# Node keys of a column pair: a broadcast DMA from a turned copy in DRAM, in place of diagonals and matrix products

**Profiler page.** One profiled execution on the slowest core, in us unless ns is written; L12 is line 12 of the kernel. 1 busy time (PEld: TensorE's weight loads), 2 busy tenths in 40 slices (PEclk: granted clock), 3 DMA queues, 4 the chain that ended last, 5 costly groups with the idle time before them and its releaser, 6 DMA issues. The chain is left out here.

```text
span 8111.3 us, 76349 instructions
## 1 busy us (share of the span) xinstructions
PE 3774.6 (47%) x17813; PEld 2996.6 (37%) x17813; DVE 4929.6 (61%) x14338; ACT 3205.1 (40%) x6852; POOL 5168.8 (64%) x4203
## 2 busy tenths in 40 slices
PE   0088830688588757471000175778856466000000
PEld 0077720577466645351000142357745455000000
DVE  4344559454487667587858664466658577554444
ACT  0033310233255422353337533578845477111223
POOL 5767766577578775646758586501147473887787
PEclk9999965899899978695555587889988778555555
DMA  7745469554499877577958786889957566555555
GB/s 283 269 74 79 78 173 352 76 79 79 78 333 352 308 251 274 180 206 255 328 206 256 209 326 229 226 290 332 336 199 283 205 200 188 208 211 185 189 173 150
DMA packets 697734, 1765.56 MB, mean 218 GB/s; under 512 B 156099, under 2 KB 311076, under 8 KB 688326
## 3 DMA queue, kind: packets, MB, share of 16 engines
q1 hardware_dynamic: 464454, 1235.34, 43.8%
q0 software_dynamic: 232832, 525.34, 25.4%
HBM read 947.37 MB, written 814.80 MB: 217 GB/s over the span
## 5 line engine op out<-in xcount | busy, mean ns | idle before, releaser
L1993 POOL DMA_INDIRECT n_g<-GSUMS,k_runrow x784 | 927.7, 1183 | 280.5 <-issue 235.9
L861 POOL DMA_INDIRECT NS<-e_tot,e_idx x392 | 648.4, 1654 | 282.0 <-ACT e_tot L1100 208.2
L1651 POOL DMA_INDIRECT e_eg<-HBT,k_nsrc x392 | 488.1, 1245 | 260.9 <-PEq L2402 120.1
L985 DVE TENSOR_SCALAR e_eq<-e_pk,z_skey 128x128 f32<-128x128 f32 x588 | 204.1, 347 | 621.3 <-DMA NS<-e_tot,e_idx 592.5
L667 PE MATMUL f_pb<-f_dg,k_ones 128*128 128x128 f32 x26 | 7.0, 446 | 1085.0 <-DVE f_dg L690 1085.0
L2118 ACT ACTIVATE e_z<-e_a,e_nb,e_rs 128x256 f32<-128x256 f32 x588 | 303.7, 592 | 446.8 <-DVE e_nb L2349 272.1
L1236 POOL DMA_INDIRECT XH<-n_o,z_home x392 | 398.5, 1017 | 121.6 <-issue 112.9
L2118 ACT ACTIVATE n_z<-n_a,n_nb,n_rs 128x256 f32<-128x256 f32 x588 | 304.4, 591 | 404.7 <-DVE n_nb L2349 282.5
L1788 DVE SCALAR_TENSOR_TENSOR e_erun<-e_erun,k_same,e_eg 128x260 f32<-128x260 f32 (+2 forms) x924 | 445.2, 482 | 12.8
L2143 ACT ACTIVATE n_a<-n_a,n_wt 128x64 f32<-128x64 f32 (+1 forms) x1568 | 424.2, 356 | 17.0 <-DMA n_a<-XH 11.5
L1453 POOL TENSOR_TENSOR n_rs<-n_ve,k_minus_half 128x8 f32<-128x8 f32 x49 | 80.2, 1636 | 536.6 <-DVE n_ve L1568 536.6
(11 more groups left out here) (406 smaller groups left out, 14578.7 us busy)
## 6 DMA issues: line engine op xcount, KB each, us to landing
NS<-z_zero SPq DMA_DIRECT2D x200, 520.0 KB
GSUMS<-e_erun SPq DMA_DIRECT2D x42, 1848.0 KB, 6.7
n_a<-X SPq DMA_DIRECT2D x147, 520.0 KB
HBT<-e_o SPq DMA_DIRECT2D x98, 528.0 KB
HBT<-n_o SPq DMA_DIRECT2D x98, 528.0 KB
e_a<-HBT SPq DMA_DIRECT2D x98, 528.0 KB
n_a<-HBT SPq DMA_DIRECT2D x98, 528.0 KB, 5.5
HA<-n_o SPq DMA_DIRECT2D x98, 528.0 KB, 8.8
```

Source lines behind the costliest of these rows:

```text
L861: pool.indirect_dma_start(out=nodes, out_offset=bass.IndirectOffsetOnAxis(ap=idx[q % DEEP][:, k:k + 1], axis=0), in_=tot[q % 2][:, k, :], ...
L1651: pool.indirect_dma_start(out=self.g[b % self.bufs][:, k, :], out_offset=None, in_=self.table, in_offset=bass.IndirectOffsetOnAxis(ap=self ...
L1993: pool.indirect_dma_start(out=self.g[:, t % self.rg * J + j, :], out_offset=None, in_=self.runs, in_offset=bass.IndirectOffsetOnAxis(ap=S[ ...
```

**Old kernel.**

| what | before |
|---|---|
| time, median of 3 runs | 8138.04 us (8130.26 to 8147.78) |
| profiled execution | 8113.0 us, span 8111.3 us |
| busy: PE, DVE, ACT, POOL | 47%, 61%, 40%, 64% |
| mean of the DMA rate | 218 GB/s |
| indirect adds into the node table (POOL, line 861) | 392 |
| comparisons of keys (DVE, line 985) | 588, 347 ns each |

**Task.**

```python
# x: 50000 x 256; edges src, dst (25000), sorted by dst
def _layer(x, node_idx, edge_idx, norm_n2e, norm_e2n, W_n2e, W_e2n):
    h = x @ W_n2e
    e = relu(segment_sum(norm_n2e[:, None] * h[node_idx], edge_idx, NUM_EDGES))
    h2 = e @ W_e2n
    n = segment_sum(norm_e2n[:, None] * h2[edge_idx], node_idx, NUM_NODES)
    return n, e
# node_idx = src, edge_idx = dst
x1, _ = _layer(x, node_idx, edge_idx, norm_n2e, norm_e2n, W0_n2e, W0_e2n)
x2, _ = _layer(relu(x1), node_idx, edge_idx, norm_n2e, norm_e2n, W1_n2e, W1_e2n)
x = layernorm(x + x2)
...                     # three more graph layers (attention, mean, attention) follow
```

**Change tried.** In the setup the whole key array `skey` (128 partitions x 196 columns) is transposed on TensorE, copied to SBUF by VectorE and stored to a DRAM tensor `KEYS` with one row for each column. In the second half of each layer the sync queue then loads the two rows of a pair with a DMA that repeats them on all 128 partitions, into one of four SBUF buffers `kt`, and the comparisons read `kt`. The diagonals on VectorE, the products with ones on TensorE and the two PSUM tiles `pk` are gone. The new loads are issued in the loop that loads the `z` tiles, on the same queue, two behind each `z` load; from pair 5 on each waits until the comparisons of the pair four earlier are done (`s_eq`), which frees its buffer.

```diff
@@ setup_phase: sync
+                sp.wait_ge(s_tc, 1)
+                for k in range(2):
+                    n = min(C - k * P, P)
+                    sp.dma_start(T["KEYS"][k * P:k * P + n, :], turned[0:n, k, :]).then_inc(s_ts, 16)
+                sp.wait_ge(s_ts, 32)
@@ setup_phase: tensor
+                pe.wait_ge(s_key, 1)
+                for k in range(2):
+                    n = min(C - k * P, P)
+                    last = pe.transpose(tk[0:n, k, :], S["skey"][:, k * P:k * P + n], S["ident"][:])
+                last.then_inc(s_tk, 1)
@@ setup_phase: vector
+                dve.wait_ge(s_tk, 1)
+                dve.tensor_copy(turned[:, 0, :], tk[:, 0, :])
+                dve.tensor_copy(turned[0:C - P, 1, :], tk[0:C - P, 1, :])
+                dve.drain().then_inc(s_tc, 1)
...
@@ hyper_layer_phase: tiles
-        dg = [s.sb(f"dg{b}", [P, 2, P]) for b in range(2)]
+        kt = [s.sb(f"kt{b}", [P, 2, P]) for b in range(DEEP)]
-        pk = [s.ps(f"pk{b}", [P, 2, P * 2]) for b in range(2)]
-        s_dg = s.sem("diag_ready")
-        s_pk = s.sem("keys_spread")
+        s_kt = s.sems("keys_loaded", DEEP)
@@ hyper_layer_phase: vector
-                def diagonals(q):
-                    c0 = column(q)
-                    if q > 2:
-                        dve.wait_ge(s_pk, q - 2)
-                    for k in range(2):
-                        last = dve.tensor_scalar(dg[q % 2][:, k, :], S["ident"][:], S["skey"][:, c0 + k:c0 + k + 1], None, ALU.mult)
-                        yield
-                    last.then_inc(s_dg, 1)
-
                 def targets(q):
                     b, d, klk = q % 2, q % DEEP, key_lk
                     mine = S["skey"][:, column(q):column(q) + 2]
-                    dve.wait_ge(s_pk, q)
+                    dve.wait_ge(s_kt[d], 16 * ((q - 1) // DEEP + 1))
                     if q > DEEP:
                         dve.wait_ge(s_tot, q - DEEP)
                         dve.wait_ge(s_add, 32 * (q - DEEP))
...
-                        ins = dve.tensor_scalar(eq[d][:, k, :], pk[b][:, spread_tile, 0:P], mine[:, own:own + 1], None, ALU.is_equal)
+                        ins = dve.tensor_scalar(eq[d][:, k, :], kt[d][:, spread_tile, :], mine[:, own:own + 1], None, ALU.is_equal)
...
-                    q = pair(tick, KEYS - 1)
-                    if q:
-                        parts.append(diagonals(q))
@@ hyper_layer_phase: tensor (last stage of each tick)
-                    q = pair(tick, KEYS - 1)
-                    if q:
-                        pe.wait_ge(s_dg, q)
-                        if q > 2:
-                            pe.wait_ge(s_eq, q - 2)
-                        for k in range(2):
-                            mm = pe.matmul(pk[q % 2][:, k, 0:P], S["ones"][:], dg[q % 2][:, k, :], start=True, stop=True)
-                        mm.then_inc(s_pk, 1)
@@ hyper_layer_phase: sync
                 for n in range(TR):
                     if n >= RR:
                         sp.wait_ge(s_t, 2 * (n - RR + 1) + 1)
                     t = TR - 1 - n
                     sp.dma_start(z[n % RR][:], sumv[:, J * t:J * (t + 1), :]).then_inc(s_z[n % RR], 16)
+                    for q in (2 * n + 1, 2 * n + 2):
+                        if q > DEEP:
+                            sp.wait_ge(s_eq, q - DEEP)
+                        sp.dma_start(kt[q % DEEP][:], keys[column(q):column(q) + 2, :].rearrange("k n -> (k n)").partition_broadcast(P)).then_inc(s_kt[q % DEEP], 16)
```

More of the change, by code:

```diff
@@ L215, in setup_phase @@
         wt = s.ps("wt", [P, KC, 2, P])
+        tk = s.ps("tk", [P, 2, P])
+        turned = s.sb("turned", [P, 2, P])
+        s_key = s.sem("keys_ready")
+        s_tk = s.sem("keys_turned")
+        s_tc = s.sem("turned_keys_copied")
+        s_ts = s.sem("turned_keys_stored")
         s_fill = s.sem("filled")
@@ L366, in _ @@
                 dve.drain().then_inc(s_diag, 1)
+                dve.sem_inc(s_key, 1)
                 for b in range(NBAT):
@@ L731, in _, with hyper_layer_phase @@
                     act.activation(wt[:], mn[:], ACT.Exp).then_inc(s_wt, 1)
-def hyper_layer_phase(nc, S, tag, table, tw, sums, w1, w2, nodes, clear, up, scatter=None, homes=None, gather=None):
+def hyper_layer_phase(nc, S, keys, tag, table, tw, sums, w1, w2, nodes, clear, up, scatter=None, homes=None, gather=None):
     RG, RR = 8, 3
@@ L2443, in gnn_kernel @@
     T = {
+        "KEYS": nc.dram_tensor("KEYS", (C, P), F32).ap(),
         "META": nc.dram_tensor("META", (NPAD, 3), I32).ap(),
@@ L2503, in gnn_kernel @@
                 last_weight_phase(nc, S, A)
-                hyper_layer_phase(nc, S, "e0", A["x"], D, T["SUMS"], S["w_n2e0"], S["w_e2n0"], T["NS0"], S["cleared0"],
+                hyper_layer_phase(nc, S, T["KEYS"], "e0", A["x"], D, T["SUMS"], S["w_n2e0"], S["w_e2n0"], T["NS0"], S["cleared0"],
                                   up=(T["NS0"], S["cleared0"], EARLY, CLEARS),
                                   scatter=(T["META"], V["midx"], V["meta"]))
-                hyper_layer_phase(nc, S, "e1", T["NS0"], SW, T["SUMS"], S["w_n2e1"], S["w_e2n1"], T["NS1"], S["cleared1"],
+                hyper_layer_phase(nc, S, T["KEYS"], "e1", T["NS0"], SW, T["SUMS"], S["w_n2e1"], S["w_e2n1"], T["NS1"], S["cleared1"],
                                   up=(T["NS1"], S["cleared1"], 0, CLEARS), homes=(S, V, T), gather=T["HOME"])
```

**Estimate beforehand.** Adds into the node table pace the second halves, 7.01 us a pair. To 8135 us come 2.5 us some 94 times, 235 us, a little for key loads and a few us of setup: 8380 us, 8 in 10 between 8230 and 8540.

**Effect.** New time over old: 1.0445, so slower.

| what | before | after |
|---|---|---|
| time, median of 8 runs each | 8136.26 us (8129.84 to 8147.78) | 8500.42 us (8481.67 to 8508.11) |
| ratio | | 1.0445, 95% interval 1.0434 to 1.0457 |
| span of the profiled execution | 8111.3 us | 8479.7 us |
| busy: PE, DVE, ACT, POOL | 47%, 61%, 40%, 64% | 45%, 57%, 38%, 61% |

What follows compares the result with a forecast made beforehand.

Steps and rivals of the forecast that it cites:

- The diagonals and products that go save next to nothing: Second halves: diagonals and products with ones are off the path that sets the end; removing them saves next to nothing.
- The z load stands behind the comparisons: Sync queue, second halves: z load waits behind key loads for comparisons, holding up a sum once every two pairs, some 94 times.
- Each round 2.5 us late, 235 us in all: Second halves: adds can start at +10.2 us after a landing, before at +7.7; 2.5 us late some 94 times, 235 us.
- The turn and the sum of equal rows: TensorE behind the z load: the turn takes 0.6 to 0.8 us and the sum 1.5 us.
- a lower clock as a risk: TensorE: a lower granted clock if it idles more could make the kernel slower than forecast; no size given.
- The start of the add behind the copy: Second halves: after the 0.6 us copy of the sum, the adds can start at about +10.2 us from the landing.
- The other terms: Second halves, counted from the landing: last comparison ends at +1.7 us, then the z load takes about 5.5 us.
- The z load takes 5.5 us, and a little more with key loads in front of it: Sync queue: z load takes about 5.5 us, estimated from a 528 KB load; key loads in front add a little more.
- A z load within 3 us would leave the time where it was: Second halves: a z load landing within 3 us closes the loop inside two periods, 8135 us; chance of the same time 0.13.
- The setup's store adds a few us at most: Setup: storing the keys to DRAM adds a few us at most.

**Why the prediction had the cause right and the size too small.**

The main cause of the 364 us is a wait put in front of another engine's load on an in-order queue. The load of each tile of run sums (`z`) is issued by the sync queue behind a key load that waits until a key buffer is free, that is until the comparisons of an earlier pair are done, and those wait for the landing of an add into the node table. TensorE has the turn of that tile ahead of the sum that the next adds need. So the adds wait for a load that starts only when earlier adds have landed. TensorE's turns waited 452.5 us for these loads, against 2.4 us before, and a round of two pairs took 17.67 us in place of 13.73 us. With twelve key buffers in place of four, every key load kept, the wait is over early and the kernel takes 8158.78 us beside 8146.78 us of the kernel before: the loss is gone.

- *The diagonals and products that go save next to nothing.* Right. The kernel with twelve key buffers has neither, and is not faster than the kernel before (ratio 1.0009, 0.9996 to 1.0023). The adds, and not VectorE or TensorE, pace this part.
- *The z load stands behind the comparisons, so a sum hangs on a load that starts only when the adds of two pairs earlier have landed, once every two pairs.* Right. In every second pair GpSimd waits for the copy of that sum, not for a landing. Some 94 such rounds were forecast; TensorE waited for 94 tiles.
- *Each round 2.5 us late, 235 us in all.* Too small: 3.94 us in a typical round, and 364 us. The terms that were mis-sized are TensorE's work behind the wait and the start of the add:
  - The turn and the sum of equal rows were taken as in the trace before, 2.1 to 2.3 us; behind a wait of 4.4 us they took 3.69 us (912.13 to 915.82 in one round of the trace after), as the granted clock was 0.50 in that stretch and 1.00 in the stretch before the wait. With TensorE fed spare products through the wait the kernel took 8407.19 us in place of 8500.42; in some of its rounds the work behind the wait still ran at half the clock. The forecast named a lower clock as a risk, without a figure.
  - The start of the add behind the copy was left 0.1 to 0.3 us by the forecast's sum; it took 0.79 us (916.46 to 917.25), and 0.80 us in the median of such rounds. In the trace before only 0.13 us lay between the end of a copy (907.85) and an add (907.98), but that copy was the next pair's: the add's own had ended at 900.84, and the landing released the add. How much of the loss the late start of the add makes was not tested by itself.
  - The other terms gave back some 0.5 us: the last comparison ended 1.19 us after the landing in place of 1.7, the `z` load was issued 0.39 us after that, and the load was 0.35 us shorter than forecast. So the adds started 11.85 us after the landing (905.40, 0.07 us ahead of the first comparison, to 917.25) in place of 10.2 us.
- *The z load takes 5.5 us, and a little more with key loads in front of it.* The total was about right (5.15 us from 906.98 to 912.13), its parts were not. The key data in front are not a small addition: with the same waits and only 1 KB of keys to a load, the `z` load was there after 4.22 us, against 5.17 us in a control with the full 128 KB, and the kernel took 8344.45 us against 8514.83 us. The wait, with next to no data, makes 198 us of the loss; the data make 170 us more, and only because the wait puts them, and the `z` load behind them, into the loop: with twelve buffers the same data cost nothing.
- *A z load within 3 us would leave the time where it was.* Not put to the test; with 4.22 us the kernel still lost 198 us.
- *The setup's store adds a few us at most.* Right as far as the traces show: the first add into the node table starts at 448.4 us in place of 447.2 us.

The Trainium skill, "TensorE: Matmul & The Clock Gate", section "HAM oscillation — how this bites in real kernels", tells of a kernel whose DMA waits bring the array back at half its clock in every tile of the loop. This trace agrees: granted clock 1.00 before the wait, 0.50 in the 4.2 us behind it, and 1.07 us for two matmuls of the sum that take 0.60 us at the full clock. The Trainium skill, "DMA: Bandwidth & Descriptors", section "Queues, rings and completion order", says that the descriptors of one issuing engine are taken in ring order on each DMA engine. That fits the 5.17 us against 4.22 us of a load with and without 128 KB ahead of it on its queue.

Part of the price with five key buffers (8246.67 us, 110 us over the kernel before) is seen but not fully taken apart. There GpSimd waits for landings again, yet the adds beside a `z` load take 8.35 us to the next add and those without one 6.67 us. The `z` load starts 0.86 us behind the add; with twelve buffers it starts 1.04 us ahead of it, with the key loads behind it, and the pair takes 6.85 us. Whether the later start or the order of the two loads does it was not tried.

**What to carry to other kernels.**

Here a wait in the sync queue's instruction list delayed the load behind it in that list. Before a load with a buffer wait goes into a loop of other loads, ask when that wait ends, counted in the ticks of the engine that needs the loads behind it. Enough buffers that the wait is over early (twelve in place of four) turned 364 us of loss into none; putting the other load first with four buffers was not tried. And when an engine is made to wait in a loop, price the work behind the wait at what it costs after an idle stretch, not at what it cost when the engine was busy (here 3.69 us in place of 2.1 to 2.3).

**What was not expected of the hardware.**

- Extra work on TensorE made the kernel faster: eight spare 128x256 products a round, 8500.42 to 8407.19 us.
- A 128 KB load ahead of a 512 KB load on one queue delayed the second by about 1 us (4.22 to 5.17 us), where 0.6 us had been expected. That is about its share of the bytes, a fifth.
- The two indirect adds of a pair took 6.67 us to the next add beside a key load alone and 8.35 us with a `z` load issued 0.86 us behind them, in one kernel.
